# Expert stage: up weights split behind the middle values and awaited chunk by chunk, one subtraction on GpSimd

## What was changed

The change has four edits, all in `experts`.

1. The low half of the middle values moves from VectorE to GpSimd, right behind the high half of the same chunk. VectorE now waits, before it writes a chunk's middle value, for that subtraction of the tile before; ScalarE had such a wait already.
2. On ScalarE the 7 high halves of the up parts of tile t+2 no longer stand among the SiLUs but in one run behind the copy of the rows. For the first tile they stand ahead of it.
3. On VectorE the 7 low halves of the up parts stand in one run behind the rows' low half; for the first tile ahead of it.
4. TensorE waits for the up parts chunk by chunk instead of for all 7.

```diff
--- before.py
+++ after.py
@@ -1899,9 +1899,9 @@
                     mm.then_inc(turned, 1)
 
                 def go_up(t):
-                    pe.wait_ge(up_split, HC * (t.n + 1))
                     pe.wait_ge(x_split, t.n + 1)
                     for f in range(HC):
+                        pe.wait_ge(up_split, HC * t.n + f + 1)
                         if f >= 2 or t.before(1):
                             pe.wait_ge(mid_done, HC * t.n + f - 1)
                         bank = ps_u[(HC * t.slot + f) % 2]
@@ -1937,16 +1937,23 @@
 
             @block.scalar
             def _(act):
+                def up_high(t):
+                    act.wait_ge(up_loaded[t.slot], 16 * (t.turn + 1))
+                    if t.before(2):
+                        act.wait_ge(u_filled, HC * (t.n - 1))
+                    for f in range(HC):
+                        nc.scalar.activation(up_hl[t.slot][:, HI, :, :, f * P:(f + 1) * P].rearrange("p m c h -> p (m c) h"),
+                                             up_in[t.slot][:, :, :, f * P:(f + 1) * P].rearrange("p m c h -> p (m c) h"), ACT.Copy,
+                                             scale=LIFT).then_inc(up_hi, 1)
+
                 def step(t):
                     nxt, new = t.plus(1), t.plus(2)
                     if nxt.within():
                         act.wait_ge(down_loaded[nxt.slot], 16 * (nxt.turn + 1))
                         if nxt.before(2):
                             act.wait_ge(y_filled, nxt.n - 1)
-                    if new.within():
-                        act.wait_ge(up_loaded[new.slot], 16 * (new.turn + 1))
-                        if new.before(2):
-                            act.wait_ge(u_filled, HC * (new.n - 1))
+                    if new.n == 0:
+                        up_high(new)
                     for f in range(HC):
                         if nxt.within():
                             act.wait_ge(u_filled, HC * nxt.n + f + 1)
@@ -1956,13 +1963,13 @@
                                                  scale=1 / LIFT).then_inc(silu_done, 1)
                             nc.scalar.activation(down_hl[nxt.slot][:, HI, f, :], down_in[nxt.slot][:, f, :], ACT.Copy,
                                                  scale=LIFT).then_inc(down_hi, 1)
-                        if new.within():
-                            nc.scalar.activation(up_hl[new.slot][:, HI, :, :, f * P:(f + 1) * P].rearrange("p m c h -> p (m c) h"),
-                                                 up_in[new.slot][:, :, :, f * P:(f + 1) * P].rearrange("p m c h -> p (m c) h"), ACT.Copy,
-                                                 scale=LIFT).then_inc(up_hi, 1)
                     if new.within():
                         act.wait_ge(turned, new.n + 1)
+                        if new.before(2):
+                            act.wait_ge(u_filled, HC * (new.n - 1))
                         nc.scalar.copy(x_hl[new.slot][:, HI, :, :], ps_x[:, :, :]).then_inc(x_hi, 1)
+                    if new.within() and new.n > 0:
+                        up_high(new)
                     if t.within():
                         act.wait_ge(y_filled, t.n + 1)
                         if t.before(2):
@@ -1989,34 +1996,30 @@
                                                    up_hl[t.slot][:, HI, :, :, at].rearrange("p m c h -> p (m c) h"),
                                                    ALU.mult, ALU.subtract).then_inc(up_split, 1)
 
-                def mid_low(t, f):
-                    dve.wait_ge(mid_hi, HC * t.n + f + 1)
-                    nc.vector.tensor_tensor(mid_hl[t.slot][:, LO, f, :], mid[:, f, :], mid_hl[t.slot][:, HI, f, :],
-                                            ALU.subtract).then_inc(mid_split, 1)
+                def rows_low(t):
+                    dve.wait_ge(x_hi, t.n + 1)
+                    nc.vector.tensor_tensor(x_hl[t.slot][:, LO, :, :], ps_x[:, :, :], x_hl[t.slot][:, HI, :, :],
+                                            ALU.subtract).then_inc(x_split, 1)
 
                 def step(t):
                     nxt, new = t.plus(1), t.plus(2)
                     for f in range(HC):
                         if nxt.within():
                             dve.wait_ge(silu_done, HC * nxt.n + f + 1)
+                            if nxt.before(1):
+                                dve.wait_ge(mid_split, HC * (nxt.n - 1) + f + 1)
                             nc.vector.scalar_tensor_tensor(mid[:, f, :], ps_u[(HC * nxt.slot + f) % 2][:, 1, :], 1 / LIFT, mid[:, f, :],
                                                            ALU.mult, ALU.mult).then_inc(mid_done, 1)
                             dve.wait_ge(down_hi, HC * nxt.n + f + 1)
                             nc.vector.scalar_tensor_tensor(down_hl[nxt.slot][:, LO, f, :], down_in[nxt.slot][:, f, :], LIFT,
                                                            down_hl[nxt.slot][:, HI, f, :], ALU.mult, ALU.subtract).then_inc(down_split, 1)
-                        if nxt.within() and f > 0:
-                            mid_low(nxt, f - 1)
-                        if new.within() and f % 2 == 1:
+                    if new.within() and new.n > 0:
+                        rows_low(new)
+                    if new.within():
+                        for f in range(HC):
                             up_low(new, f)
-                    if nxt.within():
-                        mid_low(nxt, HC - 1)
-                    if new.within():
-                        dve.wait_ge(x_hi, new.n + 1)
-                        nc.vector.tensor_tensor(x_hl[new.slot][:, LO, :, :], ps_x[:, :, :], x_hl[new.slot][:, HI, :, :],
-                                                ALU.subtract).then_inc(x_split, 1)
-                    for f in range(0, HC, 2):
-                        if new.within():
-                            up_low(new, f)
+                    if new.n == 0:
+                        rows_low(new)
                     n = t.n - 2
                     if 0 <= n < len(pieces):
                         srcs, hl, at, w = pieces[n]
@@ -2035,6 +2038,9 @@
                         pool.wait_ge(mid_done, HC * t.n + f + 1)
                         pool.sem_inc(ordered, 1)
                         nc.gpsimd.tensor_copy(mid_hl[t.slot][:, HI, f, :], mid[:, f, :]).then_inc(mid_hi, 1)
+                        pool.wait_ge(mid_hi, HC * t.n + f + 1)
+                        nc.gpsimd.tensor_tensor(mid_hl[t.slot][:, LO, f, :], mid[:, f, :], mid_hl[t.slot][:, HI, f, :],
+                                                ALU.subtract).then_inc(mid_split, 1)
                         if f == 1 and 0 <= t.n - 2 < len(pieces) and len(pieces[t.n - 2][0]) > 1:
                             n = t.n - 2
                             w = pieces[n][3]
```

## The computation

```python
scores = xf @ gate_w.T
expert_weights, expert_indices = jax.lax.top_k(scores, TOP_K)
expert_weights = jax.nn.softmax(expert_weights, axis=-1)
h1 = jnp.einsum('td,ehd->teh', xf, W1)
h3 = jnp.einsum('td,ehd->teh', xf, W3)
mid = jax.nn.silu(h1) * h3
out_all = jnp.einsum('teh,edh->ted', mid, W2)
sel = jnp.take_along_axis(out_all, expert_indices[:, :, None], axis=1)
y = jnp.sum(sel * expert_weights[:, :, None], axis=1)
```

## Baseline

| | before |
|---|---|
| median of 3 runs | 1353.35 us (1353.06 to 1358.05) |
| the profiled execution | 1352.51 us, span 1350.8 us |
| PE / PEld busy | 1057.2 us (78%) / 727.5 us (54%) |
| DVE busy | 936.0 us (69%) |
| ACT busy | 611.5 us (45%) |
| POOL busy | 434.3 us (32%) |
| the expert stage | about 538 to 917 us of the span |

### One profiled run, no edit

One profiled execution on the slowest core, in us unless ns is written; L12 is line 12 of the kernel. 1 busy time (PEld: TensorE's weight loads), 2 busy tenths in 40 slices (PEclk: granted clock), 3 DMA queues, 4 the chain that ended last, 5 costly groups with the idle time before them and its releaser, 6 DMA issues. The chain is left out here.

```text
span 1350.8 us, 26083 instructions
## 1 busy us (share of the span) xinstructions
PE 1057.2 (78%) x9362; PEld 727.5 (54%) x9362; DVE 936.0 (69%) x2598; ACT 611.5 (45%) x1228; POOL 434.3 (32%) x605
## 2 busy tenths in 40 slices
PE   3988778985699600699999999992588866999998
PEld 2655544542588500587777777781345433545554
DVE  5587787984277430788888888871699833776776
ACT  2376666774455100565566666641277650000000
POOL 4267763345066554112111212115752100100010
PEclk9699998998799755899999999995589996999999
DMA  7343445330223234665666666514542201001000
GB/s 207 114 118 104 111 111 148 102 98 1 95 77 129 80 128 167 230 212 211 228 234 231 238 228 212 204 43 148 148 124 90 65 33 58 30 24 32 25 8 16
DMA packets 127396, 164.25 MB, mean 122 GB/s; under 512 B 13075, under 2 KB 106022, under 8 KB 124326
## 3 DMA queue, kind: packets, MB, share of 16 engines
q1 hardware_dynamic: 123686, 153.41, 35.4%
q0 software_dynamic: 3584, 9.18, 2.1%
HBM read 117.01 MB, written 45.35 MB: 120 GB/s over the span
## 5 line engine op out<-in xcount | busy, mean ns | idle before, releaser
L1911 PE MATMUL moe_ps_u<-moe_x_hl,moe_up_hl 128*128 128x256 f16 x1932 | 226.4, 276 | 40.1 <-DVE moe_up_hl L1987 31.7
L1911 PEld LDWEIGHTS moe_ps_u<-moe_x_hl,moe_up_hl 128*128 128x128 f16 x1932 | 184.4, 99 | 82.1 <-DVE moe_up_hl L1987 38.1
L2160 PE MATMUL mix_ps_e<-wr_hl,mix_u_hl 128*128 128x512 f16 x768 | 172.4, 380 | 0.0
L2037 POOL CAST moe_mid_hl<-moe_mid 128x256 f16<-128x256 f32 x161 | 68.7, 426 | 312.8 <-DVE moe_mid L2002 312.8
L1987 DVE SCALAR_TENSOR_TENSOR moe_up_hl<-moe_up_in,moe_up_hl 128x512 f16<-128x512 f32 x161 | 105.2, 686 | 54.1 <-ACT moe_up_hl L1960 54.1
L547 ACT ACTIVATE dec_probs<-dec_ps_t 128x768 f32<-128x768 f32 (+1 forms) x128 | 117.1, 916 | 51.1 <-PE dec_ps_t L446 49.5
L2272 DVE SCALAR_TENSOR_TENSOR mix_acc<-mix_ps_e,mix_shares,mix_acc 128x256 f32<-128x256 f32 x256 | 110.3, 477 | 39.1 <-PE mix_ps_e L2160 38.7
L1960 ACT ACTIVATE moe_up_hl<-moe_up_in 128x512 f16<-128x512 f32 x161 | 99.1, 619 | 61.8 <-DMA moe_up_in<-in_moe_w 61.8
L2160 PEld LDWEIGHTS mix_ps_e<-wr_hl,mix_u_hl 128*128 128x128 f16 x768 | 74.9, 98 | 83.3 <-issue 1.1
L1923 PE MATMUL moe_ps_y<-moe_down_hl,moe_mid_hl 128*128 128x256 f16 x966 | 109.0, 273 | 0.0
L2002 DVE SCALAR_TENSOR_TENSOR moe_mid<-moe_ps_u,moe_mid 128x256 f32<-128x256 f32 x161 | 66.8, 415 | 51.7 <-ACT moe_mid L1955 51.6
(11 more groups left out here) (276 smaller groups left out, 1893.1 us busy)
## 6 DMA issues: line engine op xcount, KB each, us to landing
moe_up_in<-in_moe_w SPq DMA_DIRECT2D x23, 1792.0 KB, 7.5
moe_down_in<-in_moe_w SPq DMA_DIRECT2D x23, 896.0 KB, 4.7
dec_q_dram<-dec_q_hl SPq DMA_DIRECT2D x48, 128.0 KB, 2.2
dec_k_dram<-dec_k_hl SPq DMA_DIRECT2D x48, 128.0 KB, 2.0
dec_q_st<-dec_q_dram SPq DMA_DIRECT2D x64, 96.0 KB, 2.6
dec_k_st<-dec_k_dram SPq DMA_DIRECT2D x64, 96.0 KB, 2.6
xs<-zeros SPq DMA_DIRECT2D x8, 736.0 KB
moe_x_in<-xs SPq DMA_DIRECT2D x23, 256.0 KB, 4.3
```

The source lines that it names most:

```text
L1911: mm = nc.tensor.matmul(bank[:, m, :], up_hl[t.slot][:, w, m, dc, f * P:(f + 1) * P], x_hl[t.slot][:, x, dc, :], start=(dc == 0 and w == x ...
L2037: nc.gpsimd.tensor_copy(mid_hl[t.slot][:, HI, f, :], mid[:, f, :]).then_inc(mid_hi, 1)
L2160: mm = nc.tensor.matmul(ps_e[fill % RING][:, :, :], u_hl[t.slot][:, r, dc, k * P:(k + 1) * P], wr_hl[:, m, dc, 2 * q:2 * q + 2, :], start= ...
```

## Timing with the edit

Faster: a run takes 2.7% less time than it did.

| | before | after |
|---|---|---|
| median of 4 runs each, taken side by side | 1355.64 us (1353.06 to 1358.05) | 1319.40 us (1317.48 to 1321.95) |
| ratio, 95% interval | | 0.9734 [0.9704, 0.9764] |
| the profiled execution, span | 1352.51, 1350.8 | 1320.19, 1318.4 |
| PE / PEld busy | 1057.2 / 727.5 us | 1055.0 / 736.7 us |
| DVE / POOL busy | 936.0 / 434.3 us | 881.7 / 549.0 us |

The change is 36.2 us faster by the medians. Forecast were 1318 us and a saving of 35.0 us, counted from the kernel before at 1353.35 us; beside these runs it took 1355.64. In the profiled executions the span is 32.4 us shorter, and it divides so: the stage, from its first transposes to its last matmul, takes 345.5 us instead of 382.6 (37.1 less), while the unchanged code ahead of it took 3.0 us more (the first transposes start at 535.56, 532.59 before) and that behind it 1.8 us more.

What follows compares the result with a forecast made beforehand. TensorE waiting for VectorE, 1.55 us of each 15.75 us tile, was taken as the bound. Savings of 28.3 us over 20 periods plus 6.7 at the start, 35.0 together, gave 1318 us, range 1311 to 1334.

Steps and rivals of the forecast that it cites:

- The two lines of the earlier trace rows: TensorE's weight loads waiting for VectorE in the expert stage: 38.1 us for split up weights, 20.9 us for middle values.
- the 0.87 us ahead of the up products: TensorE's wait in each tile between last down product and first up product; predicted to go.
- The ring: Expert stage: matmul, SiLU, middle value, next matmul keeps up with TensorE whenever VectorE has no up parts in between.
- The period: One expert-stage tile on TensorE: from 15.75 us to 14.19 + 0.15 = 14.34 us, over 20 periods.
- The stall of 0.15 us: Cost per tile of VectorE and GpSimd waiting for each other, taken between bounds of 0 and 0.9 us.
- the prediction's slack of 0.3 to 0.4 us: VectorE's margin between ending up parts and piece of a later stage's matrix, and the next tile's first middle value.
- The odd tile: One of 20 periods, lengthened 1.1 us by a GpSimd addition stretching an up part; forecast left that in.
- case B: Shared entry of VectorE and GpSimd really stalls TensorE, 0.9 us a tile: period 15.09, 1335 us; chance 0.19.
- The start: First tiles of the expert stage: 1.8, 0.5, 3.0, and 0.5 + 0.9 us saved, together 6.7 us.
- the 0.3 that the prediction had allowed for the first up part: VectorE's first up part meets GpSimd's last cast and subtraction, losing 0.3 us if GpSimd is nearly done.
- Case C: Transfers become the bound at 223 GB/s, only the start is won: 1347 us; chance 0.06 with the do-nothing case.
- Case D: GpSimd's subtraction also holds the next chunk's middle value, 1.8 us a chunk: 33 us slower, 1386 us; chance 0.03.

Runs made afterwards that it cites:

- the run with fills: Kernel before with only the subtraction moved, GpSimd writing two zero fills instead and low halves of middle values left out: 1325.00 us, ratio 0.9763.

## Review

### Why the prediction was right, point by point

- **What bounds the stage: right.** The two lines of the earlier trace rows are gone in the steady part. The wait alone takes away the 0.87 us ahead of the up products, and the period falls by 0.81.
- **The ring keeps up with TensorE when VectorE has no up parts in between the earlier trace rows: right.** 84 up products take 9.35 us in each ordinary tile. But 'no up parts in between' is more than it needs: in the run with fills, up parts stand between the middle values as before, and the 84 take 9.34 us. What it needs is VectorE rid of the subtraction and not held by GpSimd's reads.
- **The period: 14.34 us forecast, 14.20 measured** in 16 of the 20 periods (14.25 over all, 285.07 us instead of 287.9). The stall of 0.15 us that I put on the meeting of VectorE and GpSimd does not come in an ordinary tile. The stretch is there (seven up parts in 4.53 us where the kernel with the subtraction on VectorE has 4.29), and the prediction's slack of 0.3 to 0.4 us just takes it up. Down parts have a median of 0.45 us, where I had expected 0.5 or more.
- **The odd tile: forecast 1.1 us, found 0.27.** GpSimd's one addition no longer meets an up part, but it puts GpSimd a chunk behind. The timeline after, with that addition (the one of the earlier trace rows) and the next up parts:

```profile
610.96 1.45 POOL L2048 TENSOR_TENSOR moe_raw<-moe_raw 128x512 f32<-128x512 f32 x1
...
617.08 5.32 DVE L1994 SCALAR_TENSOR_TENSOR moe_up_hl<-moe_up_in,moe_up_hl 128x512 f16<-128x512 f32 x7
617.50 0.86 POOL L2040 CAST moe_mid_hl<-moe_mid 128x256 f16<-128x256 f32 x1
618.44 0.99 POOL L2042 TENSOR_TENSOR moe_mid_hl<-moe_mid,moe_mid_hl 128x256 f16<-128x256 f32 x1
622.32 0.18 DVE L2027 SCALAR_TENSOR_TENSOR cent_hl<-moe_raw,cent_hl 128x32 f16<-128x32 f32 x1
622.42 0.41 DVE L2011 SCALAR_TENSOR_TENSOR moe_mid<-moe_ps_u,moe_mid 128x256 f32<-128x256 f32 x1
```

  The run takes 5.32 us instead of 4.53, and the first middle value is late. That is case B, in one tile of 23. That it costs only 0.27 us is luck: the piece of this tile is a small one, 0.18 us instead of 0.68. With a full piece it would be 0.5 more, some 0.8 us by my estimate from these two durations.
- **Three other periods (14.48, 14.48, 14.41) were not foreseen.** In two of them, starting at 648.75 and 805.25, the first SiLU comes 0.28 us late, though VectorE is ready; in the third the up parts start 0.14 us later and the first of them takes 1.03 us instead of 0.92; they recur at the same tiles in all three profiles of the changed kernel. Their cause is open.
- **The start: 6.7 us forecast, 6.0 found** (6.9 in each of the two later profiles of the changed kernel). Counted from the first transposes it is 1.35 ahead of the first up products (1.8), 0.3 inside them (0.5), 2.9 (3.0), then 0.6 (0.5) and 0.9 (0.9). The 1.8 is met when counted from ScalarE's first up part (5.62 us instead of 7.40); the transfer that this part waits for landed 0.4 us later behind the transposes than in the profile before. The first up products of the stage come at 546.66, 11.1 us behind the first transposes (before 12.45), for the rows' low half as forecast. Those of the second tile wait for the first up part: the trace puts that wait down to the rows' low half, but this ends at 560.69, and the first up part, stretched to 0.92 us by GpSimd's last subtraction, at 561.52, 0.1 us before the products. These 0.24 us are near the 0.3 that the prediction had allowed for the first up part.
- **The sum:** 31.1 + 6.0 = 37.1 us in the stage, 28.3 + 6.7 = 35.0 forecast. The profiled run shows only 32.4, as the unchanged rest was 4.7 us longer in it; three profiles of the changed kernel have the first transposes at 535.6, 536.2 and 532.4 us. The medians say 36.2. That 1319.40 lies so close to 1318 is in part luck: the saving was 1.2 us larger than forecast, and the kernel before, from which it is taken, 2.3 us longer in these runs than the 1353.35 I had.
- **Case B (shared entry): its mechanism is real, and its price depends on how far GpSimd is behind.** One chunk behind, in the odd tile, the up parts lose 5.32 - 4.29 = 1.03 us, where B had 1.1. With the subtraction twice, GpSimd is further behind, and it costs 2.87 us a tile. The subtraction alone in the old order gains 13.7 us instead of the 28 to 32 that I expected from it before its run, and fills in its place give the 0.87 us a tile back. The Trainium skill, "SBUF — State Buffer", section "Who interferes with whom", has GpSimd instructions that read SBUF hold such a VectorE instruction, and those that only write not; the fills agree (0.63 us beside VectorE, up parts at 0.69). The page's whole hold is not seen: in the run with the subtraction twice, four whole subtractions and two casts, 4 x 0.67 + 2 x 0.40 = 3.5 us of work alone, and parts of others lie beside the seven up parts, which take 6.94 - 4.29 = 2.65 us more. What keeps B out is that GpSimd keeps up with TensorE (1.1 us a chunk against 1.31) together with the order: the seven up parts stand where GpSimd idles for 5.29 us. I gave the order the merit of freeing the middle values alone. That holds while the subtraction is on VectorE; once it is on GpSimd, the order's 0.44 us a tile is for moving the up parts out of GpSimd's way.
- **Case C: refuted.** The stretch moves 241 GB/s, 223 before, and no engine waits for a transfer in it. **Case D: refuted** for one subtraction by the 427 ns of the middle values. The doubled subtraction makes the whole 30 us slower than before, but not in D's way: GpSimd then needs some 1.8 us a chunk, over D's 1.53, and still no middle value takes over 427 ns, and from a tile's third on they start 1.31 us apart.

How the 36 us divide can't be said by a sum. From the medians: the wait alone 20, the subtraction alone 14, both 29, order and wait 30, all three 36 to 38, order and subtraction without the wait nothing.

### What to carry to other kernels

When a consumer needs seven pieces one after the other, count each piece at its wait before moving any work: here one moved wait was over half of the gain, and without it the new order and the moved subtraction together were worth nothing. A VectorE operation moved to GpSimd is not gone; it comes back as stretch wherever both read SBUF, so move it together with an order that puts VectorE's two-input SBUF work into GpSimd's idle time and its PSUM work beside GpSimd. Judge what is left by the first late instruction: with a piece in the tile VectorE had no slack left, and a run of it that ended 0.49 us later lengthened the period by 0.48.

### What the runs showed of the hardware beyond that

- The stretch goes both ways: beside up parts GpSimd's cast took 0.86 us (0.40 alone) and its subtraction up to 1.03 (0.67), and 1.12 where it is done twice. So an engine that falls behind falls further: GpSimd's two operations, 1.1 us a chunk alone, are 1.39 us (0.57 + 0.82 on the mean) where up parts stand among them in the kernel with only the subtraction moved.
- It is smaller beside GpSimd's cast than beside its subtraction: in the kernel with fills, where its cast alone reads, the 66 up parts that met the cast had a median of 0.74 us and at most 0.92.
